# Sorted routed feed-forward: one register load for four slots, ranks in a shared matmul group, opening reordered, earlier first scatter, four row buffers

**Profile.** How to read it: one execution, slowest core, us unless ns; L and a number is a source line. 1 busy time by engine, 2 the same in 40 slices (tenths; PEclk the granted TensorE clock), 3 DMA queues, 4 the chain that set the end, 5 groups by cost and what they waited for, 6 DMA issues and landing times.

```text
span 1430.7 us, 29496 instructions
## 1 busy us (share of the span) xinstructions
PE 1291.8 (90%) x9206; PEld 987.1 (69%) x9206; DVE 981.7 (69%) x2765; ACT 888.9 (62%) x2147; POOL 441.5 (31%) x461
## 2 busy tenths in 40 slices
PE   7999998998999979999999999996789988989990
PEld 6899897884555656666666766664677767767980
DVE  7877673665657668987887978884566545677544
ACT  5566663334776567777877876774267767777420
POOL 0000001242254332400010001775137724552754
PEclk9999999999999999999999999998999999999995
DMA  9613102223465121325324200231738868885332
GB/s 344 219 51 116 53 1 79 99 89 115 166 197 181 43 78 37 125 96 181 121 89 143 86 16 13 95 116 58 310 131 275 288 204 251 239 265 184 101 118 74
DMA packets 147634, 194.72 MB, mean 136 GB/s; under 512 B 14639, under 2 KB 129941, under 8 KB 146453
## 3 DMA queue, kind: packets, MB, share of 16 engines
q1 hardware_dynamic: 132117, 150.79, 31.4%
q0 software_dynamic: 15360, 41.96, 9.4%
HBM read 107.77 MB, written 84.93 MB: 135 GB/s over the span
## 4 chain that ended last, share of the span: by engine, by line
PE 66%; DVE 12%; issue 7%; DMA 5%; ACT 5%; POOL 3%; ACTq 1%; SPq 0%; POOLq 0%; DVEq 0%
PE PS L72 9%; PE PS L74 8%; PE PS L73 8%; PE PS L3261 6%; PE PS L1417 5%; PE PS L3233 5%; PE PS L2441 5%; DMA xt_z<-zs 4%; PE PS L2458 3%; PE PS L3248 3%; PE PS L3276 3%; PE PS L1433 2%; DVE a_pt L972 2%; PE PS L1311 2%; PE PS L2433 2%
## 5 line engine op out<-in xcount | busy, mean ns | idle before, releaser
L3383 ACT ACTIVATE c_pt<-PS 100x512 f32<-100x512 f32 x256 | 139.0, 595 | 89.9 <-PE PS L3248 89.2
L3374 ACT ACTIVATE c_pr<-c_sm,c_mn 128x400 f32<-128x400 f32 x256 | 158.7, 626 | 19.2 <-DVE c_mn L3524 18.5
L2441 PE MATMUL PS<-xt_zt,xt_w1c 128*128 128x128 f32 x760 | 130.0, 294 | 18.6 <-ACT xt_w1c L2532 5.3
L3524 DVE CUSTOM_DVE_ANT_0 c_sm<-PS,c_mw 128x400 f32<-128x400 f32 x256 | 135.9, 568 | 10.7 <-PE PS L3233 9.6
L2441 PEld LDWEIGHTS PS<-xt_zt,xt_w1c 128*128 128x128 f32 x760 | 101.2, 194 | 46.4 <-issue 39.9
L3261 PE MATMUL PS<-c_pt,c_v 100*64 100x512 f32 x512 | 124.0, 605 | 0.0
L3233 PEld LDWEIGHTS PS<-c_k,c_q 64*128 64x128 f32 x768 | 62.1, 186 | 82.7 <-issue 50.6
L2458 PE MATMUL PS<-xt_w,xt_h 128*128 x380 | 115.2, 386 | 2.2 <-DVE xt_h L2617 1.3
L2532 ACT ACTIVATE xt_w1c<-xt_w 128x256 f32 x190 | 79.2, 417 | 56.0 <-PE PS L2441 38.5
L3233 PE MATMUL PS<-c_k,c_q 64*128 64x400 f32 x768 | 105.1, 379 | 9.5 <-DVE c_mn L3524 8.8
L450 POOL TENSOR_TENSOR rs<-ve,halfneg 128x4 f32<-128x4 f32 x12 | 13.4, 1117 | 320.5 <-DVE ve L465 227.0
(11 more groups left out here) (405 smaller groups left out, 3492.1 us busy)
## 6 DMA issues: line engine op xcount, KB each, us to landing
ys<-xt_y SPq DMA_DIRECT2D x190, 128.0 KB
xt_z<-zs SPq DMA_DIRECT2D x46, 512.0 KB, 5.1
zs<-x_zero SPq DMA_DIRECT2D x14, 1536.0 KB, 6.9
xt_w<-x_w SPq DMA_DIRECT2D x4, 2048.0 KB, 14.4
a_cT<-ctxT SPq DMA_DIRECT2D x4, 1601.0 KB
a_raw_nat<-ctx SPq DMA_DIRECT2D x4, 1536.0 KB
zs<-e_zero SPq DMA_DIRECT2D x2, 2944.0 KB, 21.8
ys<-e_y SPq DMA_DIRECT2D x46, 128.0 KB
```

What stands on the lines that cost most here:

```text
L2441: last = pe.matmul(PS[:, 2 + q % 2, 0:P], xt_w1c[q % 3][:, k, :], xt_zt[q % 4][:, k, :], start=k == 0, stop=k == KD - 1)
L3374: act.activation(c_pr[s % 3][h][:, :], c_sm[h][:, :], ACT.Exp, bias=c_mn[:, s % 4, h:h + 1], scale=-1.0, accum_out=c_l[:, s % 4, h:h + 1]) ...
L3383: act.activation(c_pt[u % 2][0:KW, :, :, i * P + r * DH:i * P + (r + 1) * DH].rearrange("p h t q -> p (h t) q"), PS[0:KW, BT + r, :].rearr ...
L3524: dve.tensor_tensor_reduce(c_sm[h][:, :], PS[:, BS + h, 0:WIN], c_mw[:, b * QT + i, :], 1.0, BIG, ALU.add, ALU.min, c_mn[:, s % 4, h:h + 1 ...
```

**Starting point.**

| what | value |
|---|---|
| median of the runs | 1439.62 us |
| the profiled execution | 1432.52 us, its span 1430.7 us |
| PE, DVE, ACT, POOL busy | 90%, 69%, 62%, 31% of the span |
| granted clock, mean of the span | 0.973 |
| stretch 980 to 1005 us (end of the attention) | PE busy 14.94 us of 25, clock 0.80 |
| stretch 1005 to 1020, 1020 to 1041 (opening) | PE busy 13.19 of 15, 12.77 of 21 |
| loop, 1041 to 1317 us | 276 us |
| of it 1215 to 1250 | 50 second matmuls (2 records a slot), so 25 slots in 35 us; PE busy 31.87, ACT 24.81, DVE 24.30, DMA share 0.79 |
| chunk loads `xt_z<-zs` on the chain of waits, from 1149 us on | 4.29 to 6.65 us each |
| tail, 1317 to 1430.7 us | PE busy to 1395, POOL and DVE after it |

**Task.**

```python
def _L1_ffn_ref(x, router_w, router_b, w1, b1, w2, b2, sw1, sb1, sw2, sb2):
    E, K, H = (64, 8, 64)
    ES, HS = (2, 512)
    xf = x.reshape(-1, d_)
    probs = jax.nn.softmax(xf @ router_w + router_b, axis=-1)
    tw, ti = jax.lax.top_k(probs, K)
    tw = tw / jnp.sum(tw, axis=-1, keepdims=True)
    def body(acc, p):
        W1, B1, W2, B2, e = p
        h = jax.nn.silu(xf @ W1 + B1) @ W2 + B2
        cw = jnp.sum(jnp.where(ti == e, tw, 0.0), axis=-1)
        return (acc + cw[:, None] * h, None)
    routed, _ = jax.lax.scan(body, jnp.zeros_like(xf), (w1, b1, w2, b2, jnp.arange(w1.shape[0])))
    shared = jnp.sum(jax.vmap(shared_mlp)(sw1, sb1, sw2, sb2), axis=0)
    return (routed + shared).reshape(b_, s_, d_)
x = x + _L1_xattn_ref(_layernorm(x), ctx_1024, ctx_1024, mask, ...)
x = x + _L1_ffn_ref(_layernorm(x), ...)
```

**Patch.** PE and ACT load the owners of four slots in one go, where each loaded one before every slot, and some waits that others imply are dropped; `xt_s` has three buffers. The ranks of a group's first batch are computed in the same step as the turned logits of its second batch, and those of the second batch with the counts in one step, so that a group takes 7 steps of the shared PSUM bank (`PIECES`) where it took 8. The positions move from POOL to DVE, and in both groups positions and places come earlier in DVE's order. The order of work on PE, ACT and DVE ahead of the loop is changed. The second group's gather has four row buffers where it had two. The diff, cut; unchanged lines are kept only beside changed ones:

```diff
         xt_h = [sb(f"xt_h{i}", [P, P]) for i in range(3)]
-        xt_s = [sb(f"xt_s{i}", [P, P]) for i in range(2)]
+        xt_s = [sb(f"xt_s{i}", [P, P]) for i in range(3)]
         x_k.append([sb(f"x_k{j}1", [P, XT_N, TOP1])[:, :, :] for j in range(3)])
...
         stD, sb = region("xt_rows_below", AT_S2)
-        xt_rows = [sb(f"xt_rows1{i}", [P, TOP1, D]) for i in range(2)]
-        sb("xt_rows_gap", [P, 4096])
+        xt_rows = [sb(f"xt_rows1{i}", [P, TOP1, D]) for i in range(4)]
...
                 last = pe.transpose(PS[:, bank, i * E1:(i + 1) * E1], x_lt[:, i * P:(i + 1) * P], ident[0:E1, 0:E1])
+            if b % 2 == 1:
+                wait_from(pe, XR["m"], b)
+                wait_from(pe, XR["const"], CONSTS)
+                last = x_ranks_of(pe, range(QT), PS[:, bank, QT * E1:])
             last.then_inc(XR["piece"][0], 1)
...
         def x_logits_in(dve, b, bank):
...
             wait_from(dve, XR["exp"], b * QT)
+            if b % 2 == 1:
+                dve.tensor_copy(x_rk[:, 0:QT, :], PS[:, bank, QT * E1:].rearrange("p (i e) -> p i e", e=E1)
+                                ).then_inc(XR["rank"][0], 1)
             dve.tensor_copy(x_lg[:, :, :], PS[:, bank, 0:QT * E1].rearrange("p (i e) -> p i e", e=E1)).then_inc(XR["out"][0], 1)
...
         def x_greatest(dve, b):
...
-        def x_ranks(pe, b, bank):
-            g, j0 = b // 2, b % 2 * QT
-            wait_from(pe, XR["out"], g * PIECES + 4 + b % 2)
-            wait_from(pe, XR["m"], b + 1)
-            wait_from(pe, XR["const"], CONSTS)
-            pe.matmul(PS[:, bank, 0:QT * E1], x_tri[:, :], x_m[:, j0:j0 + QT, :].rearrange("p t e -> p (t e)"), start=True,
-                      stop=False, skip_group_check=True)
-            for j in range(QT - 1):
-                n = QT - 1 - j
-                pe.matmul(PS[:, bank, (j + 1) * E1:QT * E1].rearrange("p (t e) -> p t e", e=E1), x_ones[:, :],
-                          x_m[:, j0 + j:j0 + j + 1, :].to_broadcast([P, n, E1]), start=False, stop=n == 1,
-                          skip_group_check=True)
-            for j in range(QT):
-                last = pe.matmul(PS[:, bank, QT * E1:(QT + 1) * E1], x_ones[:, :], x_m[:, j0 + j, :], start=False,
-                                 stop=j == QT - 1, skip_group_check=True)
+        def x_ranks_of(pe, tiles, out):
+            for n, j in enumerate(tiles):
+                for i in range(j + 1):
+                    last = pe.matmul(out[:, n * E1:(n + 1) * E1], x_tri[:, :] if i == 0 else x_ones[:, :],
+                                     x_m[:, j - i, :], start=i == 0, stop=i == j)
+            return last
+        def x_ranks(pe, g, bank):
+            wait_from(pe, XR["out"], g * PIECES + 4)
+            wait_from(pe, XR["m"], 2 * g + 2)
+            x_ranks_of(pe, range(QT, XT_N), PS[:, bank, 0:QT * E1])
+            for j in range(XT_N):
+                last = pe.matmul(PS[:, bank, QT * E1:(QT + 1) * E1], x_ones[:, :], x_m[:, j, :], start=j == 0,
...
-        def x_rows(g, i):
-            return xt_rows[g][i % 2]
+        def x_rows(n):
+            g, i = n // XT_N, n % XT_N
+            return xt_rows[g][i % len(xt_rows[g])]
+        def x_rows_in(n):
+            g, i = n // XT_N, n % XT_N
+            if g == 0:
+                return XT[f"rows{i % 2}"], (i // 2 + 1) * TOP1 * 16
+            return XT[f"rows{i % 4}"], ((XT_N // 2 if i % 4 < 2 else 0) + i // 4 + 1) * TOP1 * 16
...
         def x_gather(pool, g):
...
                 n = g * XT_N + i
-                wait_from(pool, XT["sum"], (n - 1) * TOP1)
+                if i >= len(xt_rows[g]):
+                    wait_from(pool, XT["sum"], (n - len(xt_rows[g]) + 1) * TOP1)
                 for k in range(TOP1):
-                    pool.indirect_dma_start(x_rows(g, i)[:, k, :], None, ys2[g][:, :],
+                    pool.indirect_dma_start(x_rows(n)[:, k, :], None, ys2[g][:, :],
                                             bass.IndirectOffsetOnAxis(ap=x_at[g][:, i, k:k + 1], axis=0)
-                                            ).then_inc(XT[f"rows{i % 2}"][0], 16)
+                                            ).then_inc(x_rows_in(n)[0][0], 16)
...
         def x_sum(dve, n, k):
...
             if k == 0:
-                wait_from(dve, XT[f"rows{i % 2}"], (n // 2 + 1) * TOP1 * 16)
+                wait_from(dve, *x_rows_in(n))
                 wait_from(dve, XR["wk"], g + 1)
             wait_from(dve, XT["sum"], n * TOP1 + k)
-            dve.scalar_tensor_tensor(X[:, n, :], x_rows(g, i)[:, k, :], x_wk[g][:, i, k:k + 1], X[:, n, :], ALU.mult, ALU.add
+            dve.scalar_tensor_tensor(X[:, n, :], x_rows(n)[:, k, :], x_wk[g][:, i, k:k + 1], X[:, n, :], ALU.mult, ALU.add
                                      ).then_inc(XT["sum"][0], 1)
...
+        def four_pairs(engine, at):
+            return nc.values_load_multi_w_load_instructions(at, engines=[engine], min_val=0, max_val=NP - 1)[1]
...
         def d_sync(sp):
...
         def d_pe(pe):
-            def second(u):
+            def second(u, tiles=range(QT)):
                 g, b = u // B, u % B
-                pe.wait_ge(DM["h_lo"], u * 4 + 4)
-                if u == 0:
-                    pe.wait_ge(DM["w_lo"], 2)
-                    pe.wait_ge(attn_done, 1)
-                if u == FIRST:
-                    wait_from(pe, XT["y_out"], GXN)
-                wait_past(pe, x_done[3], u * 2)
-                if g == ES - 1:
-                    wait_from(pe, XT["one"], B)
-                    wait_from(pe, XT["wt_out"], b + 1)
-                    wait_from(pe, XT["b2_in"], 16)
-                for i in range(QT):
+                if tiles[0] == 0:
+                    pe.wait_ge(DM["h_lo"], u * 4 + 4)
+                    if u == 0:
+                        pe.wait_ge(DM["w_lo"], 2)
+                    if u == FIRST:
+                        wait_from(pe, XT["y_out"], GXN)
+                    wait_past(pe, x_done[3], u * 2)
+                    if g == ES - 1:
+                        wait_from(pe, XT["one"], B)
+                        wait_from(pe, XT["wt_out"], b + 1)
+                        wait_from(pe, XT["b2_in"], 16)
+                for i in tiles:
                     o = PS[:, 4 + i // 2, (i % 2) * D:(i % 2 + 1) * D]
...
                         last = pe.matmul(o, d_wT[b][:, i * P:(i + 1) * P], d_b2[:, :], start=False, stop=True)
-                last.then_inc(DM["y"], 1)
+                if tiles[-1] == QT - 1:
+                    last.then_inc(DM["y"], 1)
...
             def turn_weights(b):
...
-                wait_from(pe, XT["zt"], q - 1)
+                if q < 3:
+                    wait_from(pe, XT["zt"], q - 1)
                 for k in range(KD):
...
             def first(q):
-                wait_from(pe, XT["zt"], q + 1)
                 wait_from(pe, XT["w1c"], q + 1)
-                wait_from(pe, XT["silu"], q - 1)
+                if q < 3:
+                    wait_from(pe, XT["zt"], q + 1)
+                if q == 2:
+                    wait_from(pe, XT["silu"], 1)
                 for k in range(KD):
...
             def owner(q):
...
                 if n == 0:
-                    wait_from(pe, XR["out"], g * PIECES + 7)
-                pair[q] = pe.value_load(x_of[g][0:1, n:n + 1], min_val=0, max_val=NP - 1)
+                    wait_from(pe, XR["out"], g * PIECES + 6)
+                if n % 4 == 0:
+                    four = four_pairs(mybir.EngineType.PE, x_of[g][0:1, n:n + 4])
+                    for j in range(4):
+                        pair[q + j] = four[j]
...
             def second_of(q):
-                wait_from(pe, XT["h"], q + 1)
                 if q < 2:
+                    wait_from(pe, XT["h"], q + 1)
                     pe.wait_ge(x_done[3], FIRST * 2)
-                wait_from(pe, XT["y_out"], q - 1)
+                else:
+                    wait_from(pe, XT["y_out"], q - 1)
                 pe.matmul(PS[:, 4 + q % 2, 0:D], xt_h[q % 3][:, :], xt_w2[:, bass.ds(pair[q], 1), :].squeeze(1), start=True,
...
             def tick(q):
-                if q == 3:
-                    x_ranks(pe, 2, 6)
-                if q == 5:
-                    x_ranks(pe, 3, 6)
+                if q == 2:
+                    x_ranks(pe, 1, 6)
                 if q == 14:
...
             d_hidden(pe, 1)
-            second(0)
+            pe.wait_ge(attn_done, 1)
             x_logits(pe, 2, 6)
+            second(0, range(2))
             for j in range(2):
                 ln_turn(pe, 3, B - 1, j, 7, freed=1)
+                if j == 0:
+                    second(0, range(2, QT))
             x_turn(pe, 2, 6)
-            second(1)
+            second(1, range(2))
             x_logits(pe, 3, 6)
+            second(1, range(2, QT))
             x_turn(pe, 3, 6)
...
             def weights_of(q):
+                g, n = q // NX, q % NX
+                if n == 0:
+                    wait_from(act, XR["out"], g * PIECES + 6)
+                if q == 0:
```

(134 more changed lines are left out.)

16 lines of the change are left out of this document (7 added, 9 removed).

**Forecast.** Three things were taken to bound the kernel in turn: the last attention unit, the loop of 190 slots and the tail. Gains of 8 + 20 + 3 (opening and ranks) + 14 = 45 us gave 1394 us, range 1378 to 1414.

**After the run.** The kernel now needs 1.2% less time.

The changed kernel takes 1419.78 us, the median of 4 runs (1419.37 to 1423.63), against 1439.05 us (1433.38 to 1442.01); the ratio is 0.9876, with a 95% interval of 0.9857 to 0.9896. It is 1.2% faster, where 3% was forecast (1394 us, 1378 to 1414).

What follows compares the result with a forecast made beforehand.

Steps and rivals of the forecast that it cites:

- the tail: After the loop: two more row buffers end POOL's 11.47 us stand before the seventh gather; DVE's sums run on; 14 us less.
- the attention: Last attention unit: PE's 9.71 us wait for POOL's cast of the shared weights nearly goes, clock dips less; 8 us less.
- the loop: 190 slots, about 276 us: loading four values at once saves 20 of the 39.9 us PE loses after register loads.
- The rival that was priced: In the loop, a load of four stalls PE and ACT 2 us more in each of 48 groups: 1446 us; slower, chance 0.03.
- The floor under the loop: Chunk loads limit the loop: PE already waits 11.7 us; their lead shrinks from 7.0 to 6.3 us against 5 to 6.6.
- The opening: Reordered opening and the single group of rank matmuls: may give 3 us more together.

**Why the prediction was wrong.**

The main cause of the measured outcome: the tail gave its full 14 us and the attention 6 us, but the loop, from which 20 us were expected, gave nothing. It took 278.2 us before and 280.6 us after, since the stop for a register load (the number of the slot's pair of experts, which PE and ACT each read) moved from PE to ACT, and PE waits for ACT: 36.2 us in 46 waits for the copied weights, each behind a load of four values that holds ACT for about 1 us.

**The loop: the step that failed.** The forecast took PE's 39.9 us of idle time before its matmuls as the loop's price for loading, set aside ACT's 16.4 us as overlapping, and took half of PE's as a gain, on the assumption that one load of four costs less than four loads. On ACT that gained nothing: its idle time for loading was 47.2 us in 47 stops with the load of four, and with ACT back to single loads 49.5 us in 156 stops, and the loop took 280.6 us both times. (That the two agree to the tenth is chance; another profile of the changed kernel had 284.0.) The load of four did halve what ACT's sequencer spends on loading, 48 us against 99, but single loads are half hidden behind the activation that still runs, and a load of four is not. ACT's smaller figure before the change was small only because PE, slowed by its own loads, made ACT wait 38.5 us for it anyway. Once PE was quicker ACT was the slower of the two. ACT copies the weights for a slot only one slot before PE wants them, so a stop of 1 us passes straight to PE: four slots in a row took 1.21, 1.09, 1.10 and 2.02 us.

The proof is in removal, where each slot takes a fixed pair of experts and multiplies by other weights. With the loads left out on ACT alone the loop took 268.0 us; with them out on both engines 257.1 us, and the kernel 1394.7 us. So all the loading together was worth 23.5 us of the changed kernel's loop, and the forecast of 20 us was nearly what taking every load away gives. With both engines put back to single loads the kernel took 1412.7 us, not more than the 1419.8 of the change, so the load of four alone was no gain at all. What does help is lead: the weights copied one slot further ahead gave 1408.4 us, and 1414.2 us with ACT's loads single. The rival that was priced, a load of four that stops the engines for longer than four single loads, by 2 us a group, did not come either: a group's load stopped ACT for about 1.0 us, and four single ones for 1.0 to 1.1 us together. Its price does not follow from its terms: 48 groups of 2 us are 96 us, and with the other gains kept that is far above the 1446 us given.

**The floor under the loop**, the loads of four slots' rows from memory (the chunk loads), was named rightly and did not act yet: they cost PE 6.9 us in the change, as 6.8 before. (Their lead was put at 6.3 us, which is five slots of 1.26 us; with 20 us off the loop a slot would take 1.35 us and the lead would be 6.7.) They came up when the register loads went (27.5 us in 29 waits). Issuing them two slots earlier then brought the loop to 244.4 us, where the stores of the results took over.

**The attention: mechanism right, a new cost missed.** PE was to lose its wait of 9.71 us for POOL's cast of the shared weights, and it did: the cast starts at 981.58 us and PE comes for its product at 988.31. Both moved. Counted from the 19th unit's `c_u`, the cast came 8.3 us sooner (175.4 us behind it where it was 183.7) and PE 4.9 us later. From the `c_u` of the 25th unit on, the rest of the attention was 10.8 us shorter, but the four units ahead of it, in which the ranks are computed, took 4.6 us more (69.5 us against 65.0, from the 21st unit's `c_u`), and the stage gained 6.2 us net where 8 were forecast. In these units 34 small matmuls follow each other on PE for 4.8 us and the granted clock falls from 1.00 to 0.50 on the way. In another execution of the same attention the clock stayed at 1.00 and the four units took 67.8 us: so 1.7 us of the loss went with the clock and 2.9 without it. With the wide matmuls of before in the place of the small ones the kernel took 1414.0 us, but the execution's clock fell too, and what their number costs stays open.

**The opening** was forecast 3 us shorter together with the ranks; it took 34.4 us against 34.2. The first 38 us of the loop ran at a clock of 0.79, where it was 0.91 before, and the first 30 slots took 51.1 us against 47.6. How much of that is the clock, and how much the second group's plan, which now comes sooner there, stays open.

**The tail: right.** Two more row buffers removed POOL's 11.47 us before the seventh gather, the last 32 sums took 16.97 us against 16.8 reckoned, and the tail fell by 14.0 us. With the buffers alone put into the kernel before, the tail was the same 99.2 us and the kernel 11.3 us faster.

**What to carry to other kernels.**

An idle time put down to one engine is a gain only as far as the next engine in the ring has slack, and its slack is not the idle time it shows while the first one is slow: take the suspected cost away on each engine in turn to see what each is worth. Loading several register values at once is cheaper in the sequencer, but it bunches the cost: where a producer is one step ahead of its consumer, bunching turns many half-hidden stops into a visible one, and the cheaper load pays only with a step more of lead (1419.7 us without, 1408.4 with it; single loads 1419.1 and 1414.2). Read the granted clock of several executions before laying the loss of a short stretch on its instructions: the same code took 2 to 4 us longer in ten executions than in two.

**What the runs showed of the hardware.**

A load of register values costs an engine in two parts. The load took ACT's sequencer 0.28 us for one value and 0.31 for four (medians); behind it come 0.15 us of register operations and an assertion of 0.02 for each value. A load of four left ACT idle for 0.97 us (median of 47), a single load for 0.26 (median of 156), because part of it passed while an earlier activation still ran. The Trainium skill, page "Runtime: NRT & Kernel Launch", section "Instruction fetch mechanics", puts a register load from memory at about 200 ns a register "even for bulk"; these loads are from SBUF, and here four values together took 310 ns and not four times 200.

The clock of TensorE fell from 1.00 to 0.50 in the middle of the attention while PE showed 3.00 us busy in 3.00 us. In the changed kernel the low stretch lasted from 868.3 to 875.1 us, behind two stretches of 3 us in which PE was busy for 1.74 and 2.37 us. With busy times of 1.52 and 2.59 us there, in an execution of the same code, it stayed at 1.00; with 16 wide matmuls in the place of the 34 narrow ones it fell as well, at 865.2 us. The Trainium skill, page "TensorE: Matmul & The Clock Gate", section "What's actually happening", says that activity releases the throttle and that there are two levels, 1.2 and 2.4 GHz; the levels agree with these rows, and the rows add that an engine that the profile shows as fully busy can lose the clock.
